# Rearranging the last batch of a Mamba layer with a mixture of experts: early loads, per-tile gate, fewer weights ahead of the sorted tokens

**Trace summary.** The page is one execution under the profiler, slowest core; times in us unless marked ns, Lnnn a source line. Parts: engine busy times, 40 slices in busy tenths (PEclk is TensorE's granted clock), DMA queues, the critical chain, the costliest instruction groups (busy, mean ns, idle before and its releaser), DMA issues. The chain is left out here.

```text
span 2516.7 us, 35235 instructions
## 1 busy us (share of the span) xinstructions
PE 2095.9 (83%) x8544; PEld 1231.7 (49%) x8544; DVE 2087.1 (83%) x2276; ACT 1515.3 (60%) x2586; POOL 1827.9 (73%) x1468
## 2 busy tenths in 40 slices
PE   6848669899979988899979988899979988786572
PEld 2334445455555655455555655455555545553331
DVE  3599999998989989898989989898999989993100
ACT  3646756577657856577657856577657856452211
POOL 1676897778976888688976888678986888773101
PEclk9768789799969999799969999799979999698686
DMA  3211031468354644567354654568364644575564
GB/s 105 107 59 59 18 105 46 176 194 265 86 185 147 221 165 94 181 196 259 87 187 144 224 166 93 181 196 262 87 200 131 224 162 100 183 252 152 189 226 98
DMA packets 214078, 390.89 MB, mean 155 GB/s; under 512 B 29240, under 2 KB 29496, under 8 KB 213856
## 3 DMA queue, kind: packets, MB, share of 16 engines
q1 hardware_dynamic: 199520, 354.87, 42.7%
q0 software_dynamic: 14336, 33.56, 6.3%
HBM read 302.39 MB, written 85.98 MB: 154 GB/s over the span
## 5 line engine op out<-in xcount | busy, mean ns | idle before, releaser
L1100 POOL TENSOR_TENSOR dbu<-u,Bbc 128x512 f32<-128x512 f32 x1024 | 1313.0, 1330 | 298.7 <-DVE hst L1264 297.5
L1264 DVE TENSOR_TENSOR_SCAN hst<-dA,dbu 128x512 f32<-128x512 f32 x1024 | 1202.4, 1205 | 76.6 <-ACT dA L1019 37.6
L1019 ACT ACTIVATE dA<-delta,negA 128x512 f32<-128x512 f32 x1024 | 700.9, 688 | 475.2 <-DVE hst L1264 471.6
L751 PE MATMUL hTp<-ident,hst 128*128 128x128 f32 x4096 | 612.0, 304 | 214.1 <-DVE y L1122 105.0
L751 PEld LDWEIGHTS hTp<-ident,hst 128*128 128x128 f32 x4096 | 533.8, 158 | 444.2 <-DVE y L1122 173.2
L1122 DVE SCALAR_TENSOR_TENSOR y<-hTp,Ct,y 128x1024 f32<-128x1024 f32 x512 | 645.3, 1261 | 30.6 <-PE hTp L751 20.5
L739 PE MATMUL bank<-wslot,tokT 128*128 128x512 f32 x592 | 280.4, 601 | 6.9 <-ACT tokT L988 6.9
L739 PE MATMUL bank<-hidT,delta 128*128 128x512 f32 x512 | 246.6, 627 | 19.0 <-DMA delta<-in_w_inT 9.7
L739 PE MATMUL bank<-delta,tokT 128*128 128x512 f32 x536 | 247.4, 602 | 2.7 <-issue 1.5
L739 PE MATMUL bank<-wslot,hidT 128*128 128x512 f32 x512 | 239.8, 608 | 3.0 <-ACT zs L979 2.7
L1058 POOL DMA_INDIRECT ysb<-sorted_results,place x64 | 100.4, 1568 | 154.1 <-DMA ysb<-x_scratch 136.1
(11 more groups left out here) (113 smaller groups left out, 1987.0 us busy)
## 6 DMA issues: line engine op xcount, KB each, us to landing
wslot<-in_w_expT SPq DMA_DIRECT2D x74, 1024.0 KB, 6.6
res<-in_w_expT SPq DMA_DIRECT2D x35, 1024.0 KB, 6.2
Bbc<-b_scratch SPq DMA_DIRECT2D x128, 256.0 KB, 3.4
zs<-sorted_tokens SPq DMA_DIRECT2D x120, 256.0 KB, 3.3
sorted_results<-ysb SPq DMA_DIRECT2D x120, 256.0 KB, 5.9
delta<-in_w_inT SPq DMA_DIRECT2D x16, 1024.0 KB, 14.7
wslot<-in_w_inT SPq DMA_DIRECT2D x16, 1024.0 KB, 6.6
gate_scratch<-zs SPq DMA_DIRECT2D x64, 256.0 KB, 2.0
```

The lines of the kernel that those rows point to most:

```text
L751: mm = nc.tensor.transpose(hTp[i % 2][:, tok(j)], hst[n % 2][:, j, tok(i)], ident[:, :])
L1019: nc.scalar.activation(dA[j % 2][:, :], delta[w.odd][:, j, :], ACT.Exp, scale=negA[:, j, n:n + 1]).then_inc(exp_done, 1)
L1100: nc.gpsimd.tensor_tensor(dbu[j % 4][:, :], u[w.odd][:, j, :], Bbc[n % 2][:, :], ALU.mult).then_inc(dbu_done, 1)
L1264: nc.vector.tensor_tensor_scan(hst[n % 2][:, j, :], dA[j % 2][:, :], dbu[j % 4][:, :], 0.0, ALU.mult, ALU.add).then_inc(scan_done, 1)
```

**Old kernel.**

| what | value |
| --- | --- |
| median of three runs (lowest, highest) | 2518.04 us (2515.47, 2518.21) |
| the profiled execution: its own time, span of its trace | 2518.53 us, 2516.7 us |
| busy over the span: PE, DVE, ACT, POOL | 2095.9, 2087.1, 1515.3, 1827.9 us |
| mean granted TensorE clock | 0.877 |
| 2300 to 2320 us: PE busy, granted clock, DMA | 16.02 of 20 us, 0.78, 134 GB/s |
| 2320 to 2340 us: the same | 19.41 of 20 us, 1.00, 92 GB/s |
| 2380 to 2400 us: the same | 0 of 20 us, 0.50, 389 GB/s |
| 2440 to 2460 us: the same | 19.16 of 20 us, 1.00, 119 GB/s |
| 2480 to 2500 us: the same | 0 of 20 us, 0.50, 105 GB/s |

**Task.**

```python
def _mamba_forward(...):
    xz = einsum('bld,ed->bel', hidden_states, in_proj_w)
    x, z = (xz[:, :D_INNER, :], xz[:, D_INNER:, :])
    x = _silu(causal_conv4(x) + conv_b[None, :, None])
    x_dbl = einsum('bdl,kd->blk', x, x_proj_w)        # dt_lo, Bmat, Cmat
    delta = softplus(einsum('blr,dr->bld', dt_lo, dt_proj_w) + dt_proj_b)
    def step(h, inp):                                  # 512 steps along the tokens
        h = h * exp(d_t[..., None] * A) + d_t[..., None] * B_t[:, None, :] * x_t[..., None]
        y_t = sum(h * C_t[:, None, :], axis=-1)
    y = (y + x * D) * _silu(z)
    return einsum('bld,ed->ble', y, out_proj_w)

def _ffn(x, gate_w, expert_w, expert_b):
    top_vals, top_idx = top_k(xf @ gate_w.T, 2)
    w = softmax(top_vals)
    y_all = einsum('td,eod->teo', xf, expert_w) + expert_b[None, :, :]
    return sum(take_along_axis(y_all, top_idx) * w[:, :, None], axis=1)

x = _layernorm(x + _mamba_forward(x, ...))
x = _layernorm(x + _ffn(x, ...))
```

**Change tried.**

- The epilogue segment (scan of batch 7) gets two new kinds of pieces: `next_z` loads the whole silu(z) of batch 7 into the free `y[0]`, `next_res` its residual rows into `res`. The fifth expert slot of that segment moves from `res` to `u[0]`.
- On VectorE each token tile's `y` is multiplied by silu(z) right after its last state is added, where GpSimd did it in SEG_LAST.
- The output weights of the batch before stay in `delta[0]` and are used again. Transposes of SEG_LAST go to the PSUM buffers `dA`.
- The gate's logits are computed per token tile (`logits`) after that tile's transpose.
- SyncE queues 3 expert weights (EARLY), then the first four tiles of sorted tokens, then one weight after each transposed tile. Sorted tokens and results have four buffers each instead of two.
- Batch 6 is combined in four buffers. Batch 7 is combined in `res`, where its rows already lie: SEG_END has no `fin` load.

```diff
--- before.py
+++ after.py
...
+EARLY = 3
...
-        "fin": [("sp", 0.5, [(("row", 4), "dve", 0)] if k < 2 else [(("store", k - 2), "sp", 3.5)])],
+        "fin": [("sp", 0.5, [] if alone else [(("row", 4), "dve", 0)] if k < 2 else [(("store", k - 2), "sp", 3.5)])],
+        "next_z": [("sp", 0.5, [(("yT", HALF * NT - 1), "pe", 0.1), (("z", HALF * NT - 1), "sp", 4), (("row", 72 + 12 * k), "dve", 0)])],
+        "next_res": [("sp", 0.5, [(("bias", k), "sp", 2.5)])],
...
-        "gy": [("pool", 1.4, [(("sz", k), "sp", 5), (("row", 2 * (t + 1) if t is not None else 0), "dve", 0.1)])],
+        "gy": [] if alone else [("pool", 1.4, [(("sz", k), "sp", 5), (("row", 2 * (t + 1) if t is not None else 0), "dve", 0.1)])],
...
-        "gate": [("pe", 3.0, [(("x1T", t), "act", 0.1) for t in range(NT)]), ("dve", 3.2, [(x, "pe", 0.1)]), ("act", 0.3, [(x, "dve", 0.1)])],
+        "logits": [("pe", 1.2, [(("x1T", k), "act", 0.1)])],
+        "gate": [("pe", 3.0, [(("x1T", t), "act", 0.1) for t in range(NT)])] * (not alone)
+                + [("dve", 3.2, [(x, "pe", 0.1), (("logits", NT - 1), "pe", 0.1)]), ("act", 0.3, [(x, "dve", 0.1)])],
...
+        "load_more": [("sp", 1.0, [(("xsT", k - NT), "pe", 0.1), (("load_T",), "sp", 0)])],
...
-W_LAST[2:4] = W_O
+W_LAST[2:4] = [[], []]
...
-SEG_EPI = Segment([x for x in ORDER if x not in PRO], W_ZE + W_O + W_E2, [])
-SEG_LAST = Segment(END + MIX + [x for x in MOE if x[0] != "load_E2"], W_LAST, [], 0)
-SEG_END = Segment(END, [], [], 0)
+SEG_EPI = Segment([x for x in ORDER if x not in PRO] + each("next_z", NT) + each("next_res", NT), W_ZE + W_O + W_E2, [])
+SEG_LAST = Segment(END + [x for x in MIX if x[0] not in ("load_Wo", "load_res", "sz", "x1T")] + per_tile("x1T", "logits") 
+                   + [y for x in MOE if x[0] != "load_E2" for y in [x] + [("load_more", k) for k in range(EARLY, len(LAST_SLOTS)) if x == ("load_T",) and k < NT or x == ("xsT", k - NT)]], W_LAST, [], 0)
+SEG_END = Segment([x for x in END if x[0] != "fin"], [], [], 0)
...
-        fin = ysb
+        def rows_of(w, t):
+
+            if w.seg is SEG_END:
+                return res[:, t, :]
+            return (ysb + spare)[t if w.seg is SEG_LAST else t % 2][:, :]
...
-                return delta[1 - w.odd][:, (s - 2) * KD:(s - 1) * KD, :]
+                return delta[w.odd if w.seg is SEG_LAST else 1 - w.odd][:, (s - 2) * KD:(s - 1) * KD, :]
             if s == SLOTS - 1:
-                return res[:, :, :]
-            buf = (delta[w.odd], u[0], u[1], hst[0], hst[1])[(s - 4) // 2]
+                return u[1 - w.odd][:, 0:KD, :] if w.seg is SEG_EPI else res[:, :, :]
+            buf = (delta[1 - w.odd], u[0], u[1], hst[0], hst[1])[(s - 4) // 2]
             return buf[:, s % 2 * KD:(s % 2 + 1) * KD, :]
 
+        def turned_slot(w, slot, half):
+
+            return dA[slot][:, :] if w.seg is SEG_LAST else hTp[slot][:, half * 512:(half + 1) * 512]
...
+        def tokens_of(w, k):
+
+            if w.seg is SEG_LAST:
+                return hT[:, k % NT, :], xs_last[k % NT], 16 * (k // NT + 1)
+            slot, come, tiles_in = tile_slot(k)
+            return zs[slot][:, :], xs_in[slot], w.e * (16 * tiles_in) + 16 * come
+
+        def results_of(w, k):
+
+            if w.seg is SEG_LAST:
+                return (ysb + spare)[k % NT][:, :], ys_last[k % NT], 16 * (k // NT + 1)
+            slot, come, tiles_in = tile_slot(k)
+            return ysb[slot][:, :], ys_stored[slot], w.e * (16 * tiles_in) + 16 * come
...
+                elif name == "next_z":
+
+                    t = x[1]
+                    if t == 0:
+                        sync.wait_ge(turned_full, w.turn(("yT", HALF * NT - 1))[2])
+                        sync.sem_inc(seen_sp, 1)
+                        for k in range(2):
+                            sync.wait_ge(z_stored[k], (w.b + 1) * (16 * NT))
+                            sync.sem_inc(seen_sp, 1)
+                    sync.dma_start(y[1 - w.odd][:, t, :], z_dram[w.b, tok(t), :]).then_inc(z_back, 16)
+                elif name == "next_res":
+                    t = x[1]
+                    sync.wait_ge(x1_stored[t], w.b * 16 + 1)
+                    sync.sem_inc(seen_sp, 1)
+                    sync.dma_start(res[:, t, :], hid[w.b, tok(t), :]).then_inc(res_in[t], 16)
...
-                    for k in range(2 if w.seg is not SEG_LAST else len(LAST_SLOTS)):
+                    for k in range(2 if w.seg is not SEG_LAST else EARLY):
                         load_expert(w, k)
+                elif name == "load_more":
+                    load_expert(w, x[1])
...
-                    for k in range(2):
-                        load_tokens(k)
+                    for k in range(2 if w.seg is not SEG_LAST else NT):
+                        load_tokens(w, k)
                 elif name == "xsT":
                     k = x[1]
-                    if k + 2 < TILES:
+                    ahead = k + (2 if w.seg is not SEG_LAST else NT)
+                    if ahead < TILES:
                         sync.wait_ge(turned_full, w.turn(x)[2])
                         sync.sem_inc(seen_sp, 1)
-                        load_tokens(k + 2)
+                        load_tokens(w, ahead)
...
+                elif name == "logits":
+                    t = x[1]
+                    pe.wait_ge(turned_taken, w.turn(("x1T", t))[2])
+                    mm = accumulate(ps[:, t * NE:(t + 1) * NE], lambda k: tokT[:, t, tok(k)], lambda k: gate[:, k, :], KD)
...
-                    slot, come, tiles_in = tile_slot(x[1])
-                    if come > 1:
-                        act.wait_ge(ys_stored[slot], w.e * (16 * tiles_in) + 16 * (come - 1))
-                    nc.scalar.activation(ysb[slot][:, :], ps[:, :], ACT.Copy).then_inc(bank_taken[s], 1)
+                    rows, stored, count = results_of(w, x[1])
+                    if x[1] >= (2 if w.seg is not SEG_LAST else NT):
+                        act.wait_ge(stored, count - 16)
+                    nc.scalar.activation(rows, ps[:, :], ACT.Copy).then_inc(bank_taken[s], 1)
...
-                    if t == 0 and c == 0:
+                    if t == 0 and c == 0 and w.seg is SEG_END:
+                        for k in range(NT):
+                            pool.wait_ge(ys_last[k], 16 * ((TILES - 1 - k) // NT + 1))
+                            pool.sem_inc(seen_pool, 1)
+                    elif t == 0 and c == 0:
                         for k in range(2):
                             slot, _, tiles_in = tile_slot(k)
                             pool.wait_ge(ys_stored[slot], w.d * (16 * tiles_in) + 16 * tiles_in)
                             pool.sem_inc(seen_pool, 1)
-                    if c == 0:
-                        pool.wait_ge(fin_in[t % 2], w.d * (16 * NT // 2) + 16 * (t // 2 + 1))
+                    if c == 1:
+                        pool.wait_ge(gathered[t], w.d * (16 * TOP) + 16)
+                    elif w.seg is SEG_END:
+                        pool.wait_ge(x1_stored[t], w.d * 16 + 17)
                     else:
-                        pool.wait_ge(gathered[t % 2], w.d * (16 * TOP * NT // 2) + (t // 2 * (16 * TOP) + 16))
+                        pool.wait_ge(fin_in[t], w.d * 16 + 16)
                     pool.sem_inc(seen_pool, 1)
-                    nc.gpsimd.indirect_dma_start(fin[t % 2][:, :], None, ys_dram[:, :], bass.IndirectOffsetOnAxis(ap=place[:, t, c:c + 1], axis=0),
-                                                 compute_op=ALU.add).then_inc(gathered[t % 2], 16)
+                    nc.gpsimd.indirect_dma_start(rows_of(w, t), None, ys_dram[:, :], bass.IndirectOffsetOnAxis(ap=place[:, t, c:c + 1], axis=0),
+                                                 compute_op=ALU.add).then_inc(gathered[t], 16)
...
             def last(w):
                 state_part(NB * NS - 2, NS - 2, NH - 1, 1, False)
+                dve.wait_ge(z_back, 16 * NT)
                 for i in range(NH):
                     state_part(NB * NS - 1, NS - 1, i, 1, False)
+                    dve.wait_ge(acc_done, NB * (NS * NH) - (NH - 1 - i))
+                    for h in range(HALF):
+                        part = slice(h * DM, (h + 1) * DM)
+                        nc.vector.tensor_tensor(y[1][:, i, part], y[1][:, i, part], y[0][:, i, part], ALU.mult).then_inc(gy_done, 1)
                 period(w)
 
             periods(dve, period, last, period)
```

More of the change, by code:

```diff
@@ L94, in tasks @@
                 ("sp", 0.5, [(x, "pe", 0.1)])],
-        "moe": [("pe", mm, [(("xsT", k), "act", 0.1), (("load_E",), "sp", 8), (("load_E2",), "sp", 8), (("moe", k - 3), "sp", 7)] if name == "moe" else []),
-                ("act", 0.6, [(x, "pe", 0.1), (("moe", k - 2), "sp", 4)] if name == "moe" else []), ("sp", 1.5, [(x, "act", 0.1)])],
+        "moe": [("pe", mm, [(("xsT", k), "act", 0.1), (("load_E",), "sp", 8), (("load_E2",), "sp", 8), (("load_more", k) if k >= EARLY and alone else ("load_E",), "sp", 8), (("moe", k - 3), "sp", 7)] if name == "moe" else []),
```

(53 more changed lines are left out.)

**After the run.** Faster: a run takes 2.7% less time than it did.

The changed kernel takes 2447.59 us (median of four runs, 2445.38 to 2458.86) against 2518.12 us before (2515.47 to 2520.94): the ratio is 0.9729, with a 95% interval of 0.9696 to 0.9761. That is 70.5 us less. The span of the profiled execution went from 2516.7 to 2443.6 us; the profiled execution of the changed kernel is the fastest of its four (2445.38 us).

The account below looks back on a forecast made before the run. VectorE was taken to pace the scan, and the tail behind it to be one chain. Savings of 19 + 4 + 5 + 22 + 17 = 67 us, less 2 us for the extra load, gave 2453 us, range 2440 to 2468.

Parts of the forecast that it names:

- Sorted tokens ahead of most weights: Tail, first weight to sorted tokens' landing: with three weights ahead, tokens 22 us after the first weight, not 44; 22 us saved.
- Expert tiles unchanged, weights fit beside them: Expert tiles of the tail: still bound by TensorE at 67 us, with 1 MB weights per 4.2 us just fitting beside.
- Projection starts sooner: Tail, before batch 7's first transpose: y gated on VectorE lets TensorE start near 2283.5 instead of 2302.3; 19 us saved.
- VectorE's added work: End of the scan: gating y on VectorE adds about 4 us there before its end, an estimate.
- Full clock in the projection: Output projection and transposes: TensorE finds a full clock instead of 0.78; some 4 us saved.
- Gate by token tile: After the output projection: the gate's 6.98 us come down to one tile's quarter; 5 us saved.
- Last combination: Last store to the end: no reload and four buffers bring 44 us to 27; 17 us saved.
- Extra load beside the scan: Up to the scan's end: early silu(z) and residual add 3 MB to a DMA with room; 2 us lost.
- The way in which it could have ended slower: Tail: VectorE waits on batch 6's gathers, expert tiles on each weight; about 70 us together, 2525 us; slower 0.02.

**Why the prediction was right, and where its terms were off.**

The forecast was 2453 us with a range of 2440 to 2468; the kernel takes 2447.6 instead of 2518.1. The main cause of the gain is that the tail behind the last scan waits less for transfers: silu(z) is there when the projection wants it, the sorted tokens no longer queue behind 12 weights, and the last combination neither reloads its rows nor waits for one of two buffers to come free. These three stretches give 17.1, 23.8 and 16.3, together 57.2 us of the 68.4 by which the time from the last pair of scans to the end fell in the two profiles (242.4 to 174.0 us); the other 11.2 lie in the projection and the gate. The medians differ by 70.5 us. TensorE executes the same 8544 matmuls in both, busy for 2095.9 and 2084.7 us.

- **Sorted tokens ahead of most weights (forecast 22 us, found 23.8).** The first expert tile came 45.3 us after the token places were known, now 21.5. TensorE's wait ahead of it, before and after:

```profile
2406.02 1.94 PE L787 MATMUL hTp<-ident,zs 128*128 128x128 f32 x8 [31.62 <-DMA zs<-sorted_tokens]
2349.22 1.94 PE L841 MATMUL dA<-ident,hidT 128*128 128x128 f32 x8 [7.81 <-DMA hidT<-sorted_tokens]
```

  With this part alone undone, 12 weights queued ahead of the tokens, the kernel took 2472.3 us, 24.7 more, and that stretch took 44.8 us again. This is the largest single part. The scatters set the start now, as forecast: the last of them lands at 2346.4 us (2339.93 + 6.46), and the load of the tokens is issued at 2346.47.
- **Expert tiles unchanged, weights fit beside them (forecast 67 us, found 66.4 both before and after).** This was right: TensorE waited at most 0.39 us for a token tile in the midst of the tiles. But it hangs on the four buffers, which the forecast did not say. Put into the old kernel alone, three weights ahead gained only 18.5 us: with two token buffers the 15 tiles took 73.3 us, as TensorE waited up to 4.98 us in their midst for a token tile among the weights, and the matmuls behind it took 9.14 us instead of 7.11 at a lower clock. The Trainium skill, on the page "Trainium Kernel Development and Optimization", section "Best Practices", advises to double-buffer for performance, so that DMA overlaps with compute. Here two buffers were too few once 1 MB loads shared the queue with 256 KB tiles, and four sufficed.
- **Projection starts sooner (forecast 19 us, found 17.1).** In the old kernel the multiplication by silu(z) stood at the end of 11.67 us of idle time of GpSimd, ended by the load of silu(z), and not by a gather:

```profile
2287.68 1.56 POOL L1058 DMA_INDIRECT ysb<-sorted_results,place  x1 [0.30 <-issue]
2300.92 2.48 POOL L1080 TENSOR_TENSOR y<-y,spare 128x512 f32<-128x512 f32 x2 [11.67 <-DMA spare<-gate_scratch]
```

  The forecast named the gathers and the multiplication on GpSimd as what stood in front of the first transpose. This step failed: the load of silu(z) came last. The two gathers were done at 2289.2 us (2287.68 + 1.56) and would have held the multiplication only until then. By these rows, an estimate: with silu(z) there but the gathers still in front, the first transpose would have come at 2290.5 us (2289.24 + 1.27 for the first half tile), 16.3 us after the start of the last pair of scans and not 11.0, so the load accounts for about 12 of the 17.1 us and the place behind the gathers for about 5. The size came out all the same, since it was taken as the distance between TensorE's old start and VectorE's end, whatever filled it. With silu(z) loaded early but multiplied on GpSimd, ahead of the gathers, the kernel took 2444.8 us, and its tail 174.3 us against 174.0: moving the operation to VectorE gained nothing. With output weights, residual and silu(z) loaded behind the scan and VectorE still multiplying, it took 2477.8 us, 30.2 more, and VectorE waited 29.19 us for silu(z). So the early loads carry most of this term; the gathers' share of it is the estimate above and was not tested. The run with late loads lost more than this term: it waited for all of silu(z) at once and had eight gathers beside the loads, with 277 GB/s for all together, and neither was tested by itself. The Trainium skill says on the page "DMA: Bandwidth & Descriptors", section "Queues, rings and completion order", that each DMA engine takes turns between the queue rows that have work. The trace fits that: in the same 40 us the gathers' queue took 28.4% of the engines' time and the plain loads' queue 47.3%, while the 512 KB loads took 19.2 us to land. It does not show the single turns.
- **VectorE's added work (forecast about 4 us before it ends).** It was seen: VectorE's last sum for y ended 11.1 us after the start of the last pair of scans and now ends 15.1 us after it, 4.0 us later, with the multiplications of three tiles ahead of it. TensorE starts on the first tile's transposes meanwhile, at 11.0 us, so most of this is hidden.
- **Full clock in the projection (forecast 4 us, found 5.9).** Four tiles took 38.1 us and now take 32.2. Two parts go with the clock, which was 0.78 from 2300 to 2320 us before and is 1.00 from 2280 to 2300 us now: the first 16 matmuls took 8.78 us and now 6.9, and the first eight transposes 2.31 us, now 1.04. That is 3.2 us. Another 1.2 us are eight transposes of normed rows (0.60 + 0.63 us) that ran inside this stretch before and stand behind it now. The rest are gaps of 0.3 to 0.8 us ahead of transposes and matmuls, which the new order of transposes in pairs has fewer of. That last part is read from the traces and was not tested. So the clock is worth a little less than forecast, and the rest of the 5.9 was not foreseen.
- **Gate by token tile (forecast 5 us, found 5.3).** With the gate of all tiles put back at the end that stretch took 12.5 us instead of 7.4.
- **Last combination (forecast 17 us, found 16.3).** With the reload of the rows put back and four buffers kept, the stretch took 31.1 us instead of 28.0, so the resident rows carry 3.1 us. The other 13.2 go with the buffers: in the old kernel the second pair of tiles could be loaded only after the first pair was stored, and GpSimd stood 10.12 us ahead of that pair's first gather:

```profile
2498.44 1.54 POOL L1058 DMA_INDIRECT ysb<-sorted_results,place  x1 [10.12 <-DMA ysb<-x_scratch]
```

- **Extra load beside the scan (forecast 2 us lost, none found).** The last pair of scans started at 2269.6 us in the changed kernel, and at 2271.4, 2272.5, 2274.7 and 2275.5 in four variants with the same early loads; without them it was 2274.3, 2270.3 and 2271.8. The two sets overlap, so neither a loss of 2 us nor the 4.7 us between the first two profiles can be put down to the change. With this term the sum came out at 65; the terms of the tail alone make 67, against 68.4 found.

The way in which it could have ended slower did not come about. VectorE was to be held by batch 6's gathers ahead of the projection's evictions: the gathers were issued by 2296 us and their statistics ran between two evictions, with TensorE busy for 19.50 and 19.06 us in the two stretches of 20 us from 2280 us on. And the expert tiles were to wait on each weight: they took 66.4 us, as before.

**What to carry to other kernels.**

Where a load-bound start follows a routing step, queue only what the first tiles need ahead of the data that all of them wait for, and give that data as many buffers as it takes to outlast one large transfer: the first without the second gave back 6.9 of 24.2 us. Before an operation is moved to a faster engine, look at what ended that engine's idle time: it was a load here, and the choice of engine gained nothing, while the earlier load did. Cut the tail of a pipeline into stretches on a common anchor and size each one: the terms of this forecast, sized by stretch, each came within 2 us of what was found, though one of them had the wrong wait in front. The anchor matters, as the part ahead of it varied by up to 5.9 us among these kernels.

**What the runs showed of the hardware.**

An accumulating gather of 128 rows of 2 KB occupies GpSimd for a median of 1.54 to 1.57 us in every kernel here (at most 1.90), with 0.30 us to the next where nothing is waited for, whether its rows are loaded or resident. Eight of them beside 5 MB of plain loads went with a total rate of 277 GB/s, while weights alone ran at 389; the last silu(z) load took 18.72 us from issue to landing, which the expectation of that run had not reckoned with. An idle stretch of only 4.98 us on TensorE was followed by 16 matmuls at 9.14 us instead of 7.11, so a short wait cost 7.0 us (4.98 + 9.14 - 7.11) and not 5.
